# Another order of work at the joint of two attention layers, on five engines

## What was changed

No instruction is added and none removed, and no size changes: on every engine the joint's instructions stand in another order, and three waits are new or moved. Part by part:

- **DVE, constants:** the three instructions of `constants` go from behind the first attention to ahead of it.
- **DVE, decays ahead of statistics:** the add-outs of the output product stand one place earlier among the `produce` steps; `decayed(LAST, 3)` stands after one statistic less, `low_v(LAST, 2)` and `decayed_low(LAST)` stand ahead of the last two statistics; `decayed(UNITS, 0)` stands between the second and the third `normalise`.
- **PE and ACT, last unit:** `project_v(LAST, 1, 1)` ahead of `scores(LAST)`; on ACT `high_v` ahead of `earlier`, and `high_qk` and `sigmoid` ahead of `norm.deviations(act, 0)`.
- **Second mean square ahead of the output product:** on PE `weight_sums` and `square_sums(1)` ahead of `output(PAIRS, 1)`; on DVE `mean_squares(1)` ahead of the add-outs, which then alternate with `produce` and `statistics`; on ACT `root(1)` ahead of `squares(0)`.
- **Unit 0 of the second attention:** on PE `norms(0)` ahead of `project_v(0, 0, 0)`; on ACT `inverse_norms(0)` ahead of `values_high(0, 0)`, and the high parts of batch entry 1's transposed tiles ahead of `normed_high(0)` and `squares(1)`.
- **Transposes ahead of the second values:** on PE the four `transposes` of batch entry 1 ahead of `project_v(1, 0, 1)`; on DVE `norm.low` two by two around the biases and `scaled_low(0)`.
- **POOL, biases late:** the difference behind `split_low(0, 0)`; `split_values_low(0)` behind the additions of squares and `split_low(1, 1)`; the output bias at the very end, batch entry 1 behind a wait for its last `xT_lo`, batch entry 0 behind a wait for unit 1's `qk_lo` (`qk_lo_done` at 4).

```diff
@@ -610,8 +610,8 @@
             square(4 * t + 2, 0)
             pool.wait_ge(o_hi_done, t + 1)
             nc.gpsimd.tensor_tensor(o_lo[:], raw_o[:], o_hi[:].bitcast(f32), ALU.subtract).then_inc(o_lo_done, 1)
-            difference(2 * t + 1)
             if not last:
+                difference(2 * t + 1)
                 split_low0(nc, m, pool, 2 * t + 2, 0)
             if final_square:
                 square(4 * t + 3, 1)
@@ -626,7 +626,7 @@
             pair(PAIRS - 1, last=True, final_square=False)
 
         h = Helpers()
-        h.run, h.square = run, square
+        h.run, h.square, h.difference = run, square, difference
         return h
 
     def scalar(act):
@@ -855,11 +855,11 @@
                           pr_lo[:, COL[i]:COL[i + 1]], i == 0, i == ST - 1)
             ins.then_inc(pv_done, 1)
 
-        def output(t, b):
+        def output(t, b, tiles=range(ST)):
 
             pe.wait_ge(g_lo_done, 4 * t - 2 + 2 * b)
             pe.wait_ge(o_lo_done, t)
-            for j in range(ST):
+            for j in tiles:
                 ts = slice(j * P, (j + 1) * P)
                 mm3(nc, obank[j], g_hi[:, 2 * b, ts], g_lo[:, 2 * b, ts], o_hi[:, 0, :], o_lo[:, 0, :], True, False)
                 mm3(nc, obank[j], g_hi[:, 2 * b + 1, ts], g_lo[:, 2 * b + 1, ts], o_hi[:, 1, :], o_lo[:, 1, :], False, True).then_inc(out_done, 1)
@@ -1465,6 +1465,7 @@
     sems.const_ready, sems.wv_lo_done, sems.tr_done, sems.out_added, sems.w_lo_done = const_ready, wv_lo_done, tr_done, out_added, w_lo_done
     sems.k_done, sems.v_done, sems.o_lo_done, sems.out_done, sems.g_lo_done, sems.v_lo_done, sems.pt_lo_done = (
         k_done, v_done, o_lo_done, out_done, g_lo_done, v_lo_done, pt_lo_done)
+    sems.qk_lo_done = qk_lo_done
     sems.rst_read, sems.n_done, sems.qkn_done, sems.pv_done = lg_done, n_done, qkn_done, pv_done
     return sync, gpsimd, scalar, vector, tensor, sems, between
 
@@ -1834,12 +1835,15 @@
                 prelude[1](pool)
                 attn.run()
                 after.split_low(0, 0)
-                after.split_values_low(0)
+                attn.difference(HEADS - 1)
                 attn.square(UNITS - 1, 1)
-                between.output_bias(pool, 0)
                 attn.square(UNITS, 1)
                 after.split_low(1, 1)
+                after.split_values_low(0)
+                pool.wait_ge(norm.xlo_done, TT)
                 between.output_bias(pool, 1)
+                pool.wait_ge(soft.qk_lo_done, 4)
+                between.output_bias(pool, 0)
                 after.run()
                 subtract_base(nc, m, pool, 0, 0)
                 subtract_base(nc, m, pool, 0, 1)
@@ -1856,11 +1860,11 @@
                 between.root(act, 0)
                 act.wait_ge(lin.gate_done, UNITS - 1)
                 after.split_values_high(0)
+                attn.high_v(LAST, 2)
                 attn.earlier(LAST, 3)
+                attn.high_qk(LAST)
+                attn.sigmoid(LAST, 3)
                 norm.deviations(act, 0)
-                attn.high_qk(LAST)
-                attn.high_v(LAST, 2)
-                attn.sigmoid(LAST, 3)
                 attn.gated(LAST, 3)
                 norm.high(act, 0)
                 norm.high(act, 1)
@@ -1868,19 +1872,19 @@
                 norm.high(act, 2)
                 norm.high(act, 3)
                 attn.gated(UNITS, 0)
+                after.split_high(0, 1)
+                between.root(act, 1)
                 act.wait_ge(lin.s_done, 3 * UNITS)
                 act.wait_ge(soft.const_ready, 3)
                 after.squares(0)
-                after.split_high(0, 1)
-                between.root(act, 1)
+                after.inverse_norms(0)
                 act.wait_ge(lin.pv_done, UNITS)
                 after.values_high(0, 0)
-                after.inverse_norms(0)
                 norm.deviations(act, 1)
+                for j in range(ST, TT):
+                    norm.high(act, j)
                 after.normed_high(0)
                 after.squares(1)
-                for j in range(ST, TT):
-                    norm.high(act, j)
                 after.softmax(0)
                 after.inverse_norms(1)
                 after.values_high(1, 1)
@@ -1928,66 +1932,70 @@
             def _(dve):
                 attn, after = linear[3](dve), softmax[3](dve)
                 prelude[3](dve)
+                after.constants()
                 attn.run()
-                after.constants()
                 between.mean_squares(dve, 0)
                 attn.add_out(PAIRS, 0, (0, 1))
                 between.inverse_root(dve, 0)
+                attn.add_out(PAIRS, 0, (2,))
                 between.produce(dve, 0, lin.out_added)
-                attn.add_out(PAIRS, 0, (2,))
+                attn.add_out(PAIRS, 0, (3,))
                 between.produce(dve, 1, lin.out_added)
-                attn.add_out(PAIRS, 0, (3,))
+                between.statistics(dve, 0)
                 between.produce(dve, 2, lin.out_added)
-                between.statistics(dve, 0)
+                between.statistics(dve, 1)
                 between.produce(dve, 3, lin.out_added)
-                between.statistics(dve, 1)
                 attn.decayed(LAST, 3)
+                attn.low_v(LAST, 2)
                 between.statistics(dve, 2)
+                attn.decayed_low(LAST)
                 between.statistics(dve, 3)
-                attn.decayed_low(LAST)
                 norm.variances(dve, 0)
-                attn.low_v(LAST, 2)
                 attn.low_qk(LAST)
+                attn.gated(LAST, PAIRS - 1, 3)
                 norm.scales(dve, 0)
                 dve.wait_ge(lin.gate_done, UNITS - 1)
                 dve.wait_ge(lin.o_lo_done, PAIRS)
-                for j in range(ST):
-                    norm.normalise(dve, j)
-                attn.gated(LAST, PAIRS - 1, 3)
-                attn.gated_low(LAST, 3)
+                norm.normalise(dve, 0)
+                norm.normalise(dve, 1)
                 attn.decayed(UNITS, 0)
+                norm.normalise(dve, 2)
+                norm.normalise(dve, 3)
                 attn.decayed_low(UNITS)
                 for j in range(ST):
                     norm.low(dve, j)
+                attn.gated_low(LAST, 3)
                 attn.gated(UNITS, PAIRS, 0)
-                attn.gated_low(UNITS, 0)
                 attn.add_sums(HEADS - 1)
                 between.column_sums(dve, lin.sum_done)
+                attn.gated_low(UNITS, 0)
                 dve.wait_ge(lin.qk_lo_done, UNITS)
                 after.biased(0, 0, 0)
                 after.biased(0, 0, 1)
-                attn.add_out(PAIRS, 1, (0, 1, 2))
-                after.squares_low(0)
-                attn.add_out(PAIRS, 1, (3,))
                 between.mean_squares(dve, 1)
                 between.coefficients(dve)
+                attn.add_out(PAIRS, 1, (0,))
                 between.inverse_root(dve, 1)
-                for j in range(ST, TT):
-                    between.produce(dve, j, lin.out_added)
-                    if j > ST:
-                        between.statistics(dve, j - 1)
+                between.produce(dve, ST, lin.out_added)
+                after.squares_low(0)
+                for i in range(1, ST):
+                    attn.add_out(PAIRS, 1, (i,))
+                    between.produce(dve, ST + i, lin.out_added)
+                    between.statistics(dve, ST + i - 1)
                 between.statistics(dve, TT - 1)
                 norm.variances(dve, 1)
-                after.values_low(0, 0)
                 norm.scales(dve, 1)
                 for j in range(ST, TT):
                     norm.normalise(dve, j)
+                after.values_low(0, 0)
                 after.scaled(0)
+                norm.low(dve, ST)
+                norm.low(dve, ST + 1)
                 after.biased(1, 1, 0)
                 after.biased(1, 1, 1)
                 after.scaled_low(0)
-                for j in range(ST, TT):
-                    norm.low(dve, j)
+                norm.low(dve, ST + 2)
+                norm.low(dve, ST + 3)
                 after.maxima(0)
                 after.squares_low(1)
                 after.normalise(0)
@@ -2045,9 +2053,9 @@
                 pe.wait_ge(lin.pr_done, 3 * (UNITS - 2))
                 pe.wait_ge(lin.sig_done, UNITS - 1)
                 attn.output(PAIRS, 0)
+                attn.project_v(LAST, 1, 1)
                 pe.wait_ge(lin.out_added, 8 * (PAIRS - 1) + 3)
                 attn.scores(LAST)
-                attn.project_v(LAST, 1, 1)
                 pe.wait_ge(lin.out_added, 8 * (PAIRS - 1) + 4)
                 attn.project_gate(LAST, 1, 1)
                 pe.wait_ge(between.ms_ready, 1)
@@ -2061,21 +2069,21 @@
                 attn.values(UNITS, 0)
                 pe.wait_ge(norm.xlo_done, ST)
                 after.project_qk(0, 0, 0, 0)
-                pe.wait_ge(lin.pr_done, 3 * UNITS)
-                attn.output(PAIRS, 1)
```

(6 more changed lines are left out.)

## The program it belongs to

```python
# first attention: linear, 32 heads, with a decay per head
scores = jnp.einsum('bhnd,bhmd->bhnm', cq, ck) * diag_decay
...
xf = xf * jax.lax.rsqrt(jnp.mean(xf * xf, axis=-1, keepdims=True) + EPS)
gate = jax.nn.sigmoid(hidden_states @ gate_w.T)
return gate * (norm_w * xf) @ out_w.T
# between the layers
x = x + _L0_attn_ref(xn, ...) + _L0_ffn_ref(xn, ...)
xn = _layernorm(x, axis=-1)
# second attention: softmax, 32 heads, q and k normalised over the head's 128 dimensions
q = rmsnorm(xn @ Wq + bq, gq); k = rmsnorm(xn @ Wk + bk, gk); v = xn @ Wv + bv
scores = jnp.einsum('bnhd,bmhd->bhnm', q, k) * scale
attn = jax.nn.softmax(scores, axis=-1)
```

## Where the time went without the edit

| | |
|---|---|
| median of 3 runs | 2712.4 us (2712.0 to 2712.88) |
| the profiled execution | 2713.13 us, span 2711.3 us |
| busy in the span: PE, DVE, ACT, POOL | 2671.0, 1759.8, 1754.5, 652.4 us |
| the same as shares | 99%, 65%, 65%, 24% |
| granted TensorE clock, mean | 0.996 |

### One profiled run, no edit

How to read it: one execution, slowest core, us unless ns; L and a number is a source line. 1 busy time by engine, 2 the same in 40 slices (tenths; PEclk the granted TensorE clock), 3 DMA queues, 4 the chain that set the end, 5 groups by cost and what they waited for, 6 DMA issues and landing times.

```text
span 2711.3 us, 41325 instructions
## 1 busy us (share of the span) xinstructions
PE 2671.0 (99%) x14090; PEld 2295.1 (85%) x14090; DVE 1759.8 (65%) x2672; ACT 1754.5 (65%) x2621; POOL 652.4 (24%) x399
## 2 busy tenths in 40 slices
PE   9999999999999999988999999999999999999999
PEld 6888888888888888877888888888888888888777
DVE  4455555555555555567777777777777777776665
ACT  2766666666666666647787877777778777775332
POOL 5233223332223333331111111101111111012331
PEclk9999999999999999989999999999999999999999
DMA  4111111111111111010000000000000000012221
GB/s 170 60 52 55 46 55 53 46 59 59 59 59 59 59 59 59 18 38 32 32 31 31 31 31 28 3 31 31 31 31 31 31 31 0 31 39 93 93 93 46
DMA packets 40070, 128.46 MB, mean 47 GB/s; under 512 B 5281, under 2 KB 5409, under 8 KB 39649
## 3 DMA queue, kind: packets, MB, share of 16 engines
q1 hardware_dynamic: 40032, 128.00, 13.7%
HBM read 125.88 MB, written 2.10 MB: 47 GB/s over the span
## 4 chain that ended last, share of the span: by engine, by line
PE 48%; DVE 4%; issue 1%; ACT 0%; DMA 0%; DVEq 0%; POOL 0%; SPq 0%; ACTq 0%
PE pS L87 5%; PE pS L89 5%; PE pS L88 5%; PE pQK L87 5%; PE pQK L89 5%; PE pQK L88 5%; PE pS L1389 4%; PE pG L87 2%; PE pG L89 2%; PE pG L88 2%; PE pV L89 2%; PE pV L88 2%; PE pV L87 2%; PE pQK L1425 1%; DVE sq_lo L1281 1%
## 5 line engine op out<-in xcount | busy, mean ns | idle before, releaser
L87 PE MATMUL pQK<-xT_hi,w_hi 128*128 128x512 f32 x1024 | 407.6, 398 | 2.3 <-ACT rst L1181 2.3
L89 PE MATMUL pQK<-xT_hi,w_lo 128*128 128x512 f32 x1024 | 400.0, 391 | 0.0
L88 PE MATMUL pQK<-xT_lo,w_hi 128*128 128x512 f32 x1024 | 399.4, 390 | 0.0
L87 PE MATMUL pV<-wv_hi,xT_hi 128*128 128x256 f32 x1024 | 292.5, 286 | 0.0
L88 PE MATMUL pV<-wv_lo,xT_hi 128*128 128x256 f32 x1024 | 289.6, 283 | 0.0
L89 PE MATMUL pV<-wv_hi,xT_lo 128*128 128x256 f32 x1024 | 289.6, 283 | 0.0
L597 POOL TENSOR_TENSOR sq_acc<-sq_acc,sq 128x512 f32<-128x512 f32 x64 | 82.6, 1291 | 781.2 <-ACT sq L657 781.2
L1116 POOL TENSOR_TENSOR w_lo<-raw,w_hi 128x512 fp32r<-128x512 f32 x64 | 82.6, 1316 | 747.5 <-ACT w_hi L1146 747.5
L89 PEld LDWEIGHTS pQK<-xT_hi,w_lo 128*128 128x128 f32 x1024 | 192.6, 188 | 41.2
L735 DVE TENSOR_TENSOR pr<-pS,decay 128x512 f32<-128x512 f32 (+1 forms) x128 | 73.9, 619 | 236.2 <-PE pS L89 227.1
L87 PEld LDWEIGHTS pQK<-xT_hi,w_hi 128*128 128x128 f32 x1024 | 193.1, 189 | 39.5 <-issue 2.7
(11 more groups left out here) (236 smaller groups left out, 7225.9 us busy)
## 6 DMA issues: line engine op xcount, KB each, us to landing
raw<-in_w SPq DMA_DIRECT2D x32, 768.0 KB, 4.3
raw_v<-in_v SPq DMA_DIRECT2D x32, 512.0 KB, 5.9
raw_o<-in_o SPq DMA_DIRECT2D x32, 512.0 KB, 3.5
raw<-in_w SPq DMA_DIRECT2D x32, 512.0 KB, 6.2
sw<-in_sum_w SPq DMA_DIRECT2D x32, 336.0 KB, 2.9
sm<-in_sum_m SPq DMA_DIRECT2D x32, 336.0 KB, 3.4
acc<-in_fw SPq DMA_DIRECT2D x7, 512.0 KB, 3.6
acc<-in_fm SPq DMA_DIRECT2D x7, 512.0 KB, 4.5
```

What stands on the lines that cost most here:

```text
L87: nc.tensor.matmul(dst, a_hi, b_hi, start=first, stop=False)
L88: nc.tensor.matmul(dst, a_hi, b_lo, start=False, stop=False)
L89: return nc.tensor.matmul(dst, a_lo, b_hi, start=False, stop=last)
```

## Expected

PE was taken to bound the kernel, with 30.4 us lost in the joint to idle time and low clock; 10.3 us stay, so 20 us off the median of 2712.4 gave 2692.4 us, range 2687 to 2700.

## On the chip

Faster: a run takes 0.72% less time than it did.

The changed kernel takes **2693.85 us** (median of 4 runs, 2692.51 to 2694.45) against 2712.64 us for the kernel before, measured beside it: a ratio of 0.9928 (95% interval 0.9916 to 0.994). The forecast was 2692.4 us with a range of 2687 to 2700. The profiled execution took 2693.86 us (span 2692.0, mean granted clock 0.999), 19.3 us less than that of before (2713.13, 2711.3, 0.996).

The account below looks back on a forecast made before the run.

Parts of the forecast that it names:

- The bound and the budget: PE bounds the kernel; the joint loses 30.4 us to idle time and half clock, of which 20.1 go.
- The last unit: End of the first attention: values start at 1185.0 and 1193.3, the second attention at 1195.7, with short waits left.
- The middle without a wait: Second attention's start: 26.0 us of PE work to 1221.7 without waits; the waits of 2.34 and 4.08 us go.
- The first softmax: Second attention's first scores to unit 2's projection: late biases leave waits of 3.4 and 1.0; projection starts 20.3 us earlier.
- The clock at the softmax: Turning transposes and `norms` at the first softmax likely run at low clock, costing 2.2 us in all.
- the first rival: Short PE bursts between 1184 and 1195 let the clock fall again: gain 15 to 18 us, chance 0.18.
- the second rival: Biases cost more than walked, or releases in the joint come late: gain 8 to 14 us, chance 0.10.
- the third: The stall wanders to the joint's new end, behind eight bias tiles and two spells: gain 3 us, chance 0.04.
- The fourth: The clock stays low from the bursts at 1185 until the first softmax: 16 us slower, 2728 us, chance 0.02.

Follow-up runs that it names:

- e1: The changed kernel with the last unit's order on ACT and DVE put back, PE's own move kept: 2701.44 us.
- e11: The kernel before plus only the last unit's new order on PE, ACT and DVE, with the constants at the start: 2705.68 us.
- e4: The changed kernel with POOL's earlier order put back, the difference staying moved: 2701.85 us.
- e5: The changed kernel with `norms(0)` back behind the first values' projection on PE, and its logarithm behind the values' high part on ACT: 2697.1 us.
- e12: The changed kernel with one ACT move undone, `split_high(0, 1)` behind `squares(0)` again: 2697.98 us.
- e6: The changed kernel with output biases one step later still, batch entry 1 behind unit 1's low part, batch entry 0 behind unit 2's: 2692.04 us.
- e7: The changed kernel with 7 and 9 unread matmuls added in PE's two waits around `norms(1)`: 2690.85 us.
- e8: The changed kernel with output biases one step later still and 7 and 2 unread matmuls around `norms(1)`: 2690.23 us.
- e10: The kernel before plus POOL's new order alone, the difference left where it was: 2709.96 us.

## Looking back

### Why the prediction was right, and where it was off

**The bound and the budget: right.** 30.4 us lay in the joint, 20.1 were to go, and 19.3 went.

**The last unit: right.** The values of the last unit but one were put at 1185.0 and came at 1184.84, the last values at 1193.3 and came at 1192.97, the second attention at 1195.7 and came at 1195.36. e1 shows that the moves on ACT and DVE carry 7.6 us, and e11 that with PE's move and DVE's first half they give 7.2 even alone.

**The middle without a wait: right**, with scores at 1222.2 forecast and 1222.01 measured. Its three conditions were tested one at a time: POOL's order (e4, 6.3 us), `norms` ahead of the values (e5, 2.8 us), and `wv_lo` in time. The prediction placed `wv_lo` at 1204.2 for a use at 1208.5 (it ended at 1204.09, used at 1208.45) and said nothing of why `w_lo` ahead of it could start so early; e12 shows that one line on ACT decides that, for 2.9 us of wait.

**The first softmax: the step that was off.** The price of the bias tiles was put at 1.05 us on `sq_lo` and 1.05 on the normalisings, waits of 3.4 and 1.0. Their sum is right, 4.4 forecast and 1.92 + 2.44 = 4.36 measured, but by luck, for their place is not: `sq_lo` was not held at all, and the normalisings were held for 1.84 us. So one of the prediction's own signs failed, a wait of 2 to 4 us for `sq_lo`: it was 1.92 us, as before (1.91). Nor does 1.05 follow from the rows named beside it, which give (4.46 - 1.61) / 3 = 0.95 and (3.87 - 1.91) / 4 = 0.49 us per operation. The rows of lines 994 and 1258 above show who was stopped: POOL first, then DVE twice. The Trainium skill, "SBUF — State Buffer", section "Who interferes with whom", says that issue order, not the shape of the operations, decides which of a contending DVE and GpSimd instruction blocks. The trace agrees: here `sq_lo` began at 1225.67, 0.04 us ahead of the bias tile, and kept its 1.22 us while the tile took 2.33; in e6 a later `sq_lo` began at 1258.61, behind POOL's second `w_lo` of 1258.4, and took 2.17 itself. That `sq_lo` came first hung on 0.04 us.

**The clock at the softmax: mis-sized.** 2.2 us were taken for transposes and `norms` at half clock. In fact `norms` kept the full clock and the spell came later, 1229.3 to 1236.1, with 5.53 us of work in it: half of that, 2.8, is lost, 1.1 of it in the projection behind, where the prediction had nothing. With 20.4 us won at the projection's start (20.3 forecast) this 1.1 is the difference to 19.3. e7 confirms the account from the other side: with the spell gone and DVE held as before, the time falls by 3.0 us by the medians.

**The rivals.** The spell in the short bursts did not come in the profiled execution of the change, so its time was not that of the first rival; but the profiled executions of e6, e8 and e12, which have the same order there, show it at just that place, 1193.5, for some 1.7 us rather than 2.4. Its mechanism is real, and 0.18 was no high chance for it. The rule of the Trainium skill beside it ("TensorE: Matmul & The Clock Gate", "Part 4: PE-mode transpose", that the full clock is not engaged for transposes) is not borne out in so far as transposes ran in 1.70 us at 1.00 and at about twice that at 0.50: they run at whichever clock is granted. Whether they help to raise it stays open: the change's spell ended 2.2 us into dense work, not within the transposes as the one in the earlier trace rows did. That releases would be late (the second rival) did not happen in the change; e10 and e12 show that it was one move away. Of the third, a stall at the new end of the joint is there, but with 1.84 us of holding and 1.1 us of clock instead of 17. The fourth found no support: until 1229 the granted clock stayed at 1.00.

**What stays open.** The parts undone sum to 17.6 of 19.3 us by the spans and to 20.0 of 18.8 by the medians, so the sum shows neither a rest nor an excess. Spells that move and come in some executions are of that size, and no run separates them from true interplay beyond that of e10 and e12. No run undid PE's `project_v(LAST, 1, 1)` ahead of `scores(LAST)`, behind which the wait of 1.35 us went, nor the constants' move, by itself.

### What to carry to other kernels

Where engines hand work on in turn, look at the list behind each wait and not only at the wait: POOL's part alone gave 3.3 us where undoing it cost 6.3, because the next late thing stood right behind, and a small move on ACT was the condition for it. Price every instruction ahead of a moved one on its queue by itself, and whatever feeds it. After a wait has gone, look at the clock behind what is left: a spell reaches into dense work, and matmuls that nobody reads were worth 3.0 us there, a later place of the bias tiles 1.8.

### What the runs showed of the hardware

- Who is held by whom between DVE and POOL turned with who came first: a `sq_lo` that began 0.04 us ahead of a bias tile took 1.22 us, and the tile 2.33 instead of 1.28; one that began behind a `w_lo` took 2.17 us (e6).
- One kernel's executions on one chip differ in the granted clock: three of e8 ran 2689.92 to 2690.23 us at a mean of 1.000, two 2691.57 and 2691.97 at 0.999, and the trace of one of these two has a spell at 1193.5.
- A new wait of 2.90 us in the middle (e12) brought a spell of its own in the profiled execution: the granted clock is 0.50 from 1214.5 to 1217.5, with PE busy throughout.
- Unread matmuls kept the granted clock at 1.00 where PE otherwise waited 1.92 and 2.44 us, and won 3.0 us (e7).
